# Later batches' work queued behind the first chunk's, and 128x128 products cut into 64x64 ones

### What is the reference?

```python
# inputs (B=512, 32 fields, 32 dims), W0 (1024, 128), W1 (4096, 128)
z = einsum('bhd,bmd->bhmd', inputs, inputs).reshape(b, 32 * 32, k);   x1 = einsum('bpd,pj->bjd', z, W0)
z = einsum('bhd,bmd->bhmd', inputs, x1).reshape(b, 32 * 128, k);      x2 = einsum('bpd,pj->bjd', z, W1)
out = sum(concatenate([x1, x2], axis=1), axis=-1)                     # (512, 256)
```

### What was edited?

- ScalarE's copies of `x` for octets 8 and 9, and VectorE's products for octet 8, stand behind octet 7's copies and behind the additions.
- A natural product waits only until its own PSUM bank is emptied, not for all of the chunk's copies.
- The `z1` part of a group is four 64x64 products. Partitions 0 to 63 hold two batches and 64 to 127 the other two; each half is multiplied with the 64 columns of `xb` that are not zero for it, once per 64 pairs. The upper and the lower half write different PSUM banks. There are four such banks for two octets, in place of three for one and a half, and a single accumulation bank. The columns of zeros that the 128x128 product also read are left out.
- The host's order of the batches and the places to which results are copied follow from that.

```diff
...
+ROW_B = QUAD_B // 2
...
@@ -86,12 +87,12 @@
         w_extra = sb("w_extra", [P, 2, 2, QUARTETS])
         out_sb = sb("out_sb", [P, 2, CHUNK_B])
 
-        t1_ps = [ctx.enter_context(nc.psum_tensor(f"t1_ps{k}", [P, 512], F32)) for k in range(3)]
+        t1_ps = [ctx.enter_context(nc.psum_tensor(f"t1_ps{k}", [P, 512], F32)) for k in range(4)]
         t2_ps = [ctx.enter_context(nc.psum_tensor(f"t2_ps{k}", [P, 512], F32)) for k in range(2)]
         te_ps = ctx.enter_context(nc.psum_tensor("te_ps", [P, 512], F32))
-        acc_ps = [ctx.enter_context(nc.psum_tensor(f"acc_ps{c}", [P, 512], F32)) for c in range(CHUNKS)]
-        staged_ps = [te_ps] + t1_ps + t2_ps + [acc_ps[1]]
-        natural_ps = t1_ps + t2_ps + [acc_ps[1], te_ps]
+        acc_ps = ctx.enter_context(nc.psum_tensor("acc_ps", [P, 512], F32))
+        staged_ps = [te_ps] + t1_ps + t2_ps
+        natural_ps = [t1_ps[0], t1_ps[1], t2_ps[0], t1_ps[2], t1_ps[3], t2_ps[1], te_ps]
 
         d_row1 = nc.dram_tensor("d_row1", (P, FIELDS, J), F32, kind="Internal").ap()
         d_flip1 = nc.dram_tensor("d_flip1", (FIELDS, P, J), F32, kind="Internal").ap()
@@ -151,6 +152,7 @@
         Z1_OPS = 3
         CROSS_OPS = (1, 3, 5, 6)
         NEAR_STORES, EXTRA_STORES = 8, 4
+        LATER = (CHUNK_OCTS, CHUNK_OCTS + 1)
 
         block = ctx.enter_context(nc.Block())
 
@@ -391,7 +393,7 @@
                 if o % PART_OCTS == 0:
                     dve.wait_ge(x_loaded[o // PART_OCTS], 16)
                 if o >= 2:
-                    dve.wait_ge(t1_done, 2 * (o - 1))
+                    dve.wait_ge(t1_done, o - 1)
                     dve.wait_ge(t2_done, o - 1)
                 four = xs.rearrange("p (g n i) -> p g n i", g=OCT, i=4)
                 near = z1[r][:, :, 0:64].rearrange("p g (n r) -> p g n r", n=QUARTETS)
@@ -447,7 +449,7 @@
             pair_weights()
             products(0)
             products(1)
-            for o in range(2, CHUNK_OCTS + 1):
+            for o in range(2, CHUNK_OCTS):
                 products(o)
             for n in range(NATURAL1 + NATURAL2):
                 add_natural(n)
@@ -455,7 +457,7 @@
                     add_flipped(n - 1)
             add_flipped(NATURAL1 + NATURAL2 - 1)
             add_extra()
-            for o in range(CHUNK_OCTS + 1, OCTS):
+            for o in range(CHUNK_OCTS, OCTS):
                 products(o)
 
         @block.scalar
@@ -481,13 +483,14 @@
                     act.wait_ge(te_done, o - 1)
                 act.activation(xe[o % 2][:, :, 0:FIELDS], x[:, o * OCT:(o + 1) * OCT, :], ACT.Copy).then_inc(xe_copied, 1)
 
-            def copy_t1(o, side):
-                quad = 2 * o + side
-                at = side * SIDE_B + (o % CHUNK_OCTS) * QUAD_B
-                act.wait_ge(t1_done, quad + 1)
-                if quad == 0:
+            def copy_t1(o, row):
+                bank = 2 * o + row
+                at = (o % CHUNK_OCTS) * QUAD_B + row * ROW_B
+                act.wait_ge(t1_done, o + 1)
+                if bank == 0:
                     act.wait_ge(near_stored, 16 * NEAR_STORES)
-                act.activation(t1[:, :, at:at + QUAD_B], t1_ps[quad % 3][:, :].rearrange("p (b h) -> p h b", h=FIELDS),
+                target = t1[:, :, :].rearrange("p h (c b) -> p c h b", c=2)[:, :, :, at:at + ROW_B]
+                act.activation(target, t1_ps[bank % 4][:, :].rearrange("p (c b h) -> p c h b", c=2, h=FIELDS),
                                ACT.Copy).then_inc(t1_copied, 1)
 
             def copy_t2(o):
...
@@ -524,8 +527,11 @@
                 copy_t1(o, 1)
                 copy_t2(o)
                 copy_te(o)
-                if o + 2 < OCTS:
+                if o + 2 < OCTS and o + 2 not in LATER:
                     copy_x(o + 2)
+                if o + 1 == CHUNK_OCTS:
+                    for later in LATER:
+                        copy_x(later)
                 if c > 0 and o % CHUNK_OCTS == 0:
                     copy_acc(c - 1)
             copy_acc(CHUNKS - 1)
@@ -543,9 +549,19 @@
             def natural_bank(n):
                 if n >= len(natural_ps):
                     pe.wait_ge(natural_added, n - len(natural_ps) + 1)
-                if natural_ps[n % len(natural_ps)] is te_ps:
+                else:
+                    bank_emptied(natural_ps[n])
+                return natural_ps[n % len(natural_ps)]
+
+            def bank_emptied(bank):
+                for k in range(4):
+                    if bank is t1_ps[k]:
+                        pe.wait_ge(t1_copied, max(q for q in range(2 * CHUNK_OCTS) if q % 4 == k) + 1)
+                for k in range(2):
+                    if bank is t2_ps[k]:
+                        pe.wait_ge(t2_copied, max(o for o in range(CHUNK_OCTS) if o % 2 == k) + 1)
+                if bank is te_ps:
                     pe.wait_ge(te_copied, CHUNK_OCTS)
-                return natural_ps[n % len(natural_ps)]
 
             def staged_out(bank):
                 last = max(i for i in range(STAGED) if staged_ps[i % len(staged_ps)] is bank)
...
@@ -592,8 +608,6 @@
 
             def natural_products():
                 pe.wait_ge(w_pairs_made, 7)
-                pe.wait_ge(t1_copied, 2 * CHUNK_OCTS)
-                pe.wait_ge(t2_copied, CHUNK_OCTS)
                 for n in range(NATURAL1):
                     pe.matmul(natural_bank(n)[:, :], w_pairs1[:, :], w1_piece(n), start=True, stop=True)\
                         .then_inc(natural_done, 1)
@@ -609,27 +623,32 @@
                 r, rb = o % 2, o % RING
                 pe.wait_ge(xb_loaded[rb], 16 * GROUP_B * (o // RING + 1))
                 pe.wait_ge(z1_made, Z1_OPS * (o + 1))
-                for side in range(2):
-                    quad = 2 * o + side
-                    if quad >= 3:
-                        pe.wait_ge(t1_copied, quad - 2)
+                for row in range(2):
+                    if o >= 2:
+                        pe.wait_ge(t1_copied, 2 * o + row - 3)
                     else:
-                        staged_out(t1_ps[quad])
-                    for i in range(QUAD):
-                        g = side * QUAD + i
-                        last = pe.matmul(t1_ps[quad % 3][:, i * P:(i + 1) * P], z1[r][:, g, :], xb[rb][:, :, g, :],
-                                         start=True, stop=True)
-                    last.then_inc(t1_done, 1)
+                        staged_out(t1_ps[2 * o + row])
+                for g in range(OCT):
+                    for row in range(2):
+                        rows = slice(row * 64, row * 64 + 64)
+                        batches = xb[rb][rows, 2 * row:2 * row + 2, g, :]
+                        bank = t1_ps[(2 * o + row) % 4]
+                        for col in range(2):
+                            pairs = slice(col * 64, col * 64 + 64)
+                            last = pe.matmul(bank[pairs, g * 64:(g + 1) * 64], z1[r][rows, g, pairs], batches,
+                                             start=True, stop=True, tile_position=(row * 64, col * 64))
+                last.then_inc(t1_done, 1)
                 pe.wait_ge(z2_made, o + 1)
                 if o >= 2:
                     pe.wait_ge(t2_copied, o - 1)
                 else:
                     staged_out(t2_ps[o])
                 for g in range(OCT):
-                    cols = slice(g * 64, (g + 1) * 64)
-                    pe.matmul(t2_ps[r][0:64, cols], z2[r][:, g, 0:64], xb[rb][:, :, g, HALF:FIELDS],
+                    side, i = divmod(g, QUAD)
+                    batches = t2_ps[r][:, :].rearrange("p (c q i n) -> p c q i n", c=2, q=2, i=QUAD)[:, side, :, i, :]
+                    pe.matmul(batches[0:64], z2[r][:, g, 0:64], xb[rb][:, :, g, HALF:FIELDS],
                               start=True, stop=True, tile_position=(0, 0))
-                    last = pe.matmul(t2_ps[r][64:128, cols], z2[r][:, g, 64:128], xb[rb][:, :, g, 0:HALF],
+                    last = pe.matmul(batches[64:128], z2[r][:, g, 64:128], xb[rb][:, :, g, 0:HALF],
                                      start=True, stop=True, tile_position=(0, 64))
                 last.then_inc(t2_done, 1)
                 pe.wait_ge(ze_made, o + 1)
...
@@ -689,8 +709,8 @@
     import concourse.bacc as bacc
     from concourse.bass_utils import run_bass_kernel_spmd
 
-    x = np.asarray(r_inputs).reshape(CHUNKS, 2, CHUNK_OCTS, QUAD, GROUP_B, FIELDS, DIMS)
-    by_dim = x.transpose(4, 6, 0, 2, 1, 3, 5).reshape(P, OCTS * OCT, FIELDS)
+    x = np.asarray(r_inputs).reshape(CHUNKS, 2, CHUNK_OCTS, 2, QUAD, 2, FIELDS, DIMS)
+    by_dim = x.transpose(3, 5, 7, 0, 2, 1, 4, 6).reshape(P, OCTS * OCT, FIELDS)
     w0 = np.asarray(L0_rec_W0)
     arrays = {
         "x_dims": by_dim.reshape(P, -1),
...
```

More of the change, by code:

```diff
@@ L43, with squares_kernel @@
 HJ = FIELDS * J
-def quads_kernel(nc, x_dims, w0_turned, w0_rows, w1, out):
+ROW_B = QUAD_B // 2
+def squares_kernel(nc, x_dims, w0_turned, w0_rows, w1, out):
     with ExitStack() as ctx:
@@ L511, in copy_acc @@
                     act.wait_ge(out_stored, 32 * c)
```

(11 more changed lines are left out.)

### What did one profiled run look like?

The page is one execution under the profiler, slowest core; times in us unless marked ns, Lnnn a source line. Parts: engine busy times, 40 slices in busy tenths (PEclk is TensorE's granted clock), DMA queues, the critical chain, the costliest instruction groups (busy, mean ns, idle before and its releaser), DMA issues.

```text
span 173.0 us, 3234 instructions
## 1 busy us (share of the span) xinstructions
PE 156.3 (90%) x1372; PEld 122.2 (71%) x1372; DVE 64.5 (37%) x125; ACT 60.5 (35%) x109; POOL 36.5 (21%) x77
## 2 busy tenths in 40 slices
PE   6999999999999900199999999999999999999992
PEld 5643445999999900134388888899999998888881
DVE  0918300576666000649998000037776600000000
ACT  2166686666766200600000000057766752000001
POOL 8991000255444440000000000005550000000000
PEclk9999999999999995559999999999999999999999
DMA  5999999699996599496460000003011005919001
GB/s 173 383 275 313 253 271 326 196 376 291 293 353 210 193 304 346 191 205 148 99 280 0 0 0 4 0 0 97 30 41 27 0 4 106 212 45 331 36 0 61
DMA packets 17422, 28.00 MB, mean 162 GB/s; under 512 B 1984, under 2 KB 10432, under 8 KB 16960
## 3 DMA queue, kind: packets, MB, share of 16 engines
q1 hardware_dynamic: 15360, 25.69, 48.9%
q0 software_dynamic: 2048, 2.10, 4.5%
HBM read 17.30 MB, written 10.49 MB: 161 GB/s over the span
## 4 chain that ended last, share of the span: by engine, by line
PE 71%; SPq 17%; DMA 8%; ACT 1%; issue 1%; POOL 0%; POOLq 0%
PE acc_ps L655 16%; PE t_ps L620 9%; PE acc_ps L659 8%; SPq L215 8%; PE t_ps L598 5%; PE t_ps L630 5%; DMA x<-x_dims 4%; PE te_ps L644 4%; PE acc_ps L669 4%; PE acc_ps L558 3%; PE t_ps L582 3%; SPq L227 3%; PE t_ps L565 2%; SPq L232 2%; PE t_ps L603 2%; PE acc_ps L666 2%
## 5 line engine op out<-in xcount | busy, mean ns | idle before, releaser
L332 POOL DMA_DIRECT2D xb<-x_dims x64 | 32.0, 506 | 93.1 <-PE te_ps L644 92.9
L490 ACT ACTIVATE t<-t_ps 128x512 f32<-128x512 f32 x32 | 19.0, 597 | 46.7 <-PE t_ps L620 46.6
L399 DVE TENSOR_TENSOR z<-x 128x384 f32<-128x384 f32 x16 | 8.9, 559 | 66.1 <-PE t_ps L632 45.8
L620 PE MATMUL t_ps<-xb,z 128*128 128x128 f32 x256 | 32.6, 281 | 0.0
L620 PEld LDWEIGHTS t_ps<-xb,z 128*128 128x128 f32 x256 | 29.9, 191 | 3.1 <-issue 3.1
L655 PE MATMUL acc_ps<-t,v 128*128 128x256 f32 x128 | 28.2, 381 | 0.0
L655 PEld LDWEIGHTS acc_ps<-t,v 128*128 128x128 f32 x128 | 24.2, 190 | 4.2 <-issue 1.0
L412 DVE TENSOR_TENSOR z<-x 128x1024 f32<-128x1024 f32 x16 | 19.5, 1220 | 0.0
L598 PE MATMUL t_ps<-w_sb,w_pairs 128*128 128x512 f32 x12 | 8.2, 842 | 12.2 <-ACT t L497 12.2
L630 PE MATMUL t_ps<-xb,z 128*64 128x64 f32 x256 | 18.3, 225 | 0.0
L632 PE MATMUL t_ps<-xb,z 128*64 128x64 f32 x256 | 18.3, 225 | 0.0
(11 more groups left out here) (72 smaller groups left out, 132.6 us busy)
## 6 DMA issues: line engine op xcount, KB each, us to landing
d_te<-te SPq DMA_DIRECT2D x4, 768.0 KB, 8.1
w_sb<-w SPq DMA_DIRECT2D x8, 256.0 KB, 4.9
x<-x_dims SPq DMA_DIRECT2D x4, 512.0 KB, 8.4
xb<-x_dims POOLq DMA_DIRECT2D x64, 32.0 KB, 4.9
v<-d_row SPq DMA_DIRECT2D x1, 2048.0 KB, 8.7
gram<-d_te SPq DMA_DIRECT2D x2, 1024.0 KB, 5.9
d_row<-te SPq DMA_DIRECT2D x4, 256.0 KB, 3.3
d_flip<-te SPq DMA_DIRECT2D x4, 256.0 KB, 3.2
```

The source lines that it names most:

```text
L332: pool.dma_start(xb[r][rows, b, :, :].rearrange("p g f -> p (g f)"), x_dims[rows, cols])\
L490: act.activation(t1[:, :, at:at + QUAD_B], t1_ps[quad % 3][:, :].rearrange("p (b h) -> p h b", h=FIELDS), ACT.Copy).then_inc(t1_copied, 1)
L620: last = pe.matmul(t1_ps[quad % 3][:, i * P:(i + 1) * P], z1[r][:, g, :], xb[rb][:, :, g, :], start=True, stop=True)
```

### How long did it take before?

| before | us or share |
|---|---|
| time, median of 3 (lowest to highest) | 174.46 (174.41 to 175.17) |
| profiled execution: time, span | 175.06, 173.0 |
| PE, PEld busy | 156.3 (90%), 122.2 (71%) |
| DVE, ACT, POOL busy | 64.5 (37%), 60.5 (35%), 36.5 (21%) |
| idle ahead of the natural products (L598), released by ACT `t` L497 | 12.2 |
| idle of ACT ahead of L482 (`xe` from `x`), released by the load of `x` | 13.4 |
| PE products of L620, of L630 and L632, of L644 | x256, x256 and x256, x256 |

### What was predicted before the run?

The prediction took TensorE to bound the kernel nearly everywhere, except in the gap ahead of the natural products. Its sum was 174.5 - 12.15 - 2.9 - 13.9 + 1 = 146.5 us, range 143 to 156.

### Did it help?

The changed kernel takes 165.37 us (median of 4, 164.95 to 166.64) against 174.44 us for the kernel before in the same runs: 0.95 of it, with an interval of 0.942 to 0.958. That is 9.1 us less, where 28 us less had been forecast, and it lies outside the range. The profiled execution took 166.64 us, its span is 164.6 us.

The account below looks back on a forecast made before the run.

Parts of the forecast that it names:

- The products themselves: z1 products of an octet: four quarters run side by side, 1.1 us for 1.98, 13.9 us less over sixteen octets.
- the quarters' weight loads queue up: Rival on z1: four quarters cost two pairs, 0.118 us per pass, z1 gains nothing, about 160 us; chance a quarter, points between included.
- each quarter pays for a change of shape: Rival on z1: 0.20 us per quarter, z1 4.2 us, 35 us more against 15 gained, 194 us; chance of slower 0.01.
- The octet at 3.1 us in both chunks: All sixteen octets: each falls from 3.94 to about 3.1 us, which VectorE (2.8 us) and ScalarE (about 2.4 us) can follow.
- The gap and the slow natural products: Ahead of the natural products: 12.15 us idle comes back; five products take 4.3 us instead of 7.21, another 2.9 us.
- The loads in time: Weights' loads due later than TensorE reaches them; te's HBM round trip behind x loads lands just in time; 1 us allowed.

### Why was the prediction wrong?

The forecast was 146.5 us (143 to 156), from 174.5 us before. Measured were 165.4 us. The direction was right, the gain was 9.1 us in place of 28. All of that gain came from the reordering: with it alone the kernel took 159.9 us, and the 64x64 products, which were to bring another 13.9 us, cost 5.5 us.

**The main cause: in the first chunk TensorE ran out of instructions.** A pass (one record of a product, with its weight load) is two instructions, and TensorE's instructions come in packets of 16 KB, about 126 passes. The 64x64 products need 112 passes per octet where 64 were needed, in 3.05 us of work and not 3.94, so a packet lasts 3.4 us and not 7.8. Beside a DMA share of 0.88 the packets ended 4.3 to 7.8 us apart, and TensorE stood still for 13.7 us in seven pauses, six of them 125 or 126 passes behind the one before. Each ended 1.3 to 1.6 us after such a packet had landed. The first chunk's octets took 42.86 us; the same octets in the second chunk, at a DMA share of 0.12, took 26.41 us.

Runs that changed one thing each show it. With the later work queued behind but z1 kept as 128x128 products, the stretch took 31.30 us without a pause, beside a DMA share of 0.89. With two of the four 64x64 products per group left out, at the same shape and about the same traffic and time per octet (3.03 us), the stretch took 29.86 us and two pauses were left, of 3.6 us together. With TensorE's octets held back until the loads had landed, it took 27.88 us at a DMA share of 0.13. With the 64x64 products in the second chunk only, the whole kernel took 155.2 us, 10 us less than with them in both. What stays open is which of the other transfers delay the packets: one took 0.9 to 1.2 us in either chunk, but started 1.9 to 5.1 us after a pause in the first and 1.4 to 1.8 us after one in the second.

On this the Trainium skill, in "Runtime: NRT & Kernel Launch" under "Instruction fetch mechanics", says that instructions come in 16 KiB blocks of 256 by a DMA queue of the engine's own, and that fetching is hidden because the sequencer issues more slowly than the blocks are filled. The trace agrees on the size (packets of 16,384 bytes, pauses 126 passes apart) and contradicts the last part: here a block was used up in 3.4 us and the next came 4.3 to 7.8 us after the one before.

**The products themselves: right.** The step said that the four 64x64 products of a group (quarters) run as closely side by side as the two half-width products of z2, and put z1 at 1.1 us per octet; it measured 1.09. Its two rivals, that the quarters' weight loads queue up (about 160 us) and that each quarter pays for a change of shape (194 us), did not happen: either would have made z1 1.9 us or more.

**The octet at 3.1 us in both chunks: here the prediction failed.** It went on from TensorE's own time to VectorE (2.8 us per octet) and ScalarE (2.4 us) and found that both can follow. They could. It never asked what brings TensorE its instructions and so put that at nothing, though the page before had the queue (11 packets of instructions for 1372 passes) and showed the DMA queues full in just that stretch. So 13.9 us were booked for z1 at sixteen octets. Against the kernel with the later work queued behind and 128x128 products, the second chunk gave back 5.1 us (31.48 to 26.41 us), and the first lost 11.6 us (31.30 to 42.86). The forecast had 24.6 us for each chunk's octets: the first took 18.3 us more and the second 1.8 us. Less the 1 us allowed, that is the miss of 19 us, within a few tenths; the stretches are from the profiled execution, which took 1.3 us more than the median.

**The clock after a pause: not in the forecast.** Of the first chunk's 42.86 us, 13.7 are pauses and 29.15 are work that takes 24.4 us (8 x 3.05) at full clock. About 3.2 of the other 4.7 us, by an estimate from the granted clock of three rows, are work at a lower granted clock: 3.92 us at 0.60 behind the pause of 3.90 us, and 3.61 us at about 0.56 behind the one of 2.98 us (te's sixteen passes took 1.95 us there, against 0.87). Behind a pause of 2.99 us the clock stayed at 1.00. The last 1.5 us were not taken apart.

**The gap and the slow natural products: right.** Forecast were 12.15 us back for the idle time ahead of the natural products and 2.9 us for their slow clock. With the later work queued behind and the 128x128 products kept, they follow the octets at once and take 10.64 us in place of 13.23, 2.6 us less; the kernel took 159.9 us, and the two terms taken from 174.5 us give 159.4.

**The loads in time: not put to the test.** The forecast allowed 1 us for the weights' loads and te's round trip through HBM, with the first chunk's octets ending at about 54 us (29.2 + 24.6). They ended at 72.06 us, so that nothing held TensorE up behind them (the natural products and the two `output` took 10.65, 26.10 and 26.13 us) says little. The earliest end in any run was 59.45 us, with two of the four products left out, and there the natural products followed at once as well. No run shows what an end at 54 us would have met.

### What carries over to other kernels?

Cutting a product into more and smaller ones buys TensorE time and costs instructions: work out how long 256 of an engine's instructions last before and after the cut, and look at the DMA share of that stretch. Here, beside a share of 0.86 to 0.90, eight octets had no pause with 7.8 us per block, 0.1 us of pauses with 6.1 us, 3.6 us with 4.8 us, and 10.0 and 13.7 us with 3.4 us; at 0.12 to 0.13 they had none with 4.8 us and 1.1 us with 3.4 us. Where the DMA queues are full keep the form with fewer instructions, and use the small products where they are nearly empty; here that choice was worth 10 us. Idle time put down to "issue" in the middle of a run of like products, at equal distances counted in instructions, points to instructions and not to data.

### What did the runs show of the hardware that was not expected?

- A pause ends 1.3 to 1.6 us after its packet of instructions ends, in nine pauses of two kernels' first chunks. Even at a DMA share of 0.12 a block that lasts 3.4 us wasn't always there in time: three pauses of 0.34 to 0.44 us in the second chunk, where the packets ended 4.0 to 4.1 us apart.
- Four products of 64 partitions x 64 pairs run side by side (64 passes in 1.09 us, 0.068 us for four), and so do two of them in opposite corners (32 passes in 1.08 us). Two products of 64 partitions x 128 pairs, in different halves of the partitions and into different PSUM banks, do not: 32 passes in 1.93 us, 0.060 us each. The Trainium skill, "TensorEngine Tiling (Array Packing)", section "Tiling Modes", lists both forms as independent tiles that can load and multiply in parallel; the trace agrees for 64x64 and not for 64x128. Why was not tried.
- 96 instructions per octet that wait for a semaphore long reached made an octet take 11.6 us in place of 3.9 us, in both chunks. A part of that is the granted clock, which fell to 0.68 to 0.69; how large a part was not separated.
